# Two layers of linear attention and routed experts on one core: layer 1's attention with one stretch of 64x64 products a step

## The diff under test

TensorE's order in a step is now: keys, turns of normalised rows if any, queries, outputs turned, the product with Wo (odd steps) and the logits, keys turned, values; then inter, scores, update, intra with nothing between them. For that the product with Wo and the logits go to free columns of banks 4 and 5, the fourth head pair's update goes to bank 1, and the turned outputs get a second buffer. VectorE's sum at mid-tile has a semaphore of its own, so that inter waits for it and not for the sum at the tile's end. The bounds of GpSimd's indirect DMAs are moved into registers once.

```diff
+    def bound(self, name, last):
+        register = self.pool.alloc_register(name)
+        self.pool.reg_mov(register, last)
+        return self.pool.snap(register, min_val=0, max_val=last)
...
-                bounds_check=NSLOT - 1, oob_is_err=False).then_inc(S["dma_sent"], 16)
+                bounds_check=self.slots_bound, oob_is_err=False).then_inc(S["dma_sent"], 16)
...
     def inter_tensor(self, i):
...
-        pe.wait_ge(S["c_state"], 2 * i + 2)
...
+        if self.last_tile(i):
+            pe.wait_ge(S["c_state"], 2 * i + 2)
+        else:
+            pe.wait_ge(S["c_state"], 2 * i + 1)
+            pe.wait_ge(S["c_mid"], self.mids(i))
...
     def update_tensor(self, i):
...
-        pe.wait_ge(S["c_Sm"], max(0, i))
+        if i:
+            pe.wait_ge(S["c_state"], 2 * i)
+        if i < 2:
+            pe.wait_ge(S["c_Sm"], i)
+        else:
+            pe.wait_ge(S["c_KTc"], i + 1)
...
     def l1_tensor(self):
...
+            if i % 8 == 5 and i >= 8:
+                self.tiles_turned(self.xn1, "c_xn3", i // 8 - 1, [("c_state", 2 * i + 1)])
+            if i % 8 == 7 and i // 8 + 2 < NGRP:
+                self.tiles_turned(self.xn1, "c_xn1", i // 8 + 2, [("c_state", 2 * i + 1)])
             if 8 <= i and i // 8 + 1 < NGRP:
                 self.queries_block(i // 8 + 1, i % 8)
...
             if known(i - 1):
                 self.outputs_turned(i - 1)
+            if i in self.OUTPUT_AT:
+                self.output1_tensor(self.OUTPUT_AT[i])
+            if i in self.LOGITS_AT:
+                self.logits_tensor(self.LOGITS_AT[i], [])
...
-            if known(i):
-                self.scores_tensor(i)
-                self.inter_tensor(i)
...
+            self.inter_tensor(i)
+            self.scores_tensor(i)
...
             if known(i + 1):
                 self.update_tensor(i + 1)
-            if known(i):
-                self.intra_tensor(i)
+            self.intra_tensor(i)
...
+    def mid_three(self, i):
+        v, S = self.dve, self.S
+        v.wait_ge(S["c_U"], i + 1)
+        if (i // 2) % TB == 0:
+            ins = v.tensor_copy(self.state_part(self.mid), self.bank[6][:, 0:390])
+        else:
+            ins = v.tensor_tensor(self.state_part(self.mid), self.bank[6][:, 0:390], self.state_part(self.state[i % 3]),
+                                  ALU.add)
+        ins.then_inc(S["c_state" if self.last_tile(i) else "c_mid"], 1)
...
             if known(i):
-                self.state_three(i)
+                self.mid_three(i)
+                self.new_three(i)
+            if i in self.OUTPUT_AT:
+                self.output1_vector(self.OUTPUT_AT[i])
+            if i in self.LOGITS_AT:
+                self.logits_vector(self.LOGITS_AT[i])
```

More of the change, by code:

```diff
@@ L314, in l0_gpsimd @@
         self.sent = 0
+        self.slots_bound = self.bound("slots_bound", NSLOT - 1)
         g.memset(self.empty[:, :, 0:D], 0.0)
@@ L1141, in experts_gpsimd @@
         g, S = self.pool, self.S
+        self.rows_bound = self.bound("rows_bound", 2 * NT * P - 1)
         g.wait_ge(S["dma_zeroed"], 2 * B * 16)
@@ L1164, in send_outputs @@
             ap=self.row[:, e % 4, a:a + 1], axis=0), in_=self.ey[:, e % 2, a, :], in_offset=None,
-            bounds_check=2 * NT * P - 1, oob_is_err=False).then_inc(self.S[done], 16)
+            bounds_check=self.rows_bound, oob_is_err=False).then_inc(self.S[done], 16)
     FIRST = (slice(0, 3), slice(3, ST))
@@ L1357, in first_slots_vector @@
             v.wait_ge(S["e_tr"], k + 1)
-            v.tensor_copy(self.xeT[:, 0, 0, cols], got).then_inc(S["e_xh"], 1)
-            v.wait_ge(S["e_xh"], k + 1)
+            self.slots_rounded = self.vs.did(v.tensor_copy(self.xeT[:, 0, 0, cols], got))
+            v.wait_ge(self.vs.sem, self.slots_rounded)
             v.tensor_tensor(self.xeT[:, 0, 1, cols], got, self.xeT[:, 0, 0, cols].bitcast(F32), ALU.subtract
@@ L1366, in slots_high @@
         v.wait_ge(S["e_up"], 2 * NB * max(0, e - 1))
-        v.tensor_copy(self.xeT[:, e % 2, 0, :], self.turned_slots()).then_inc(S["e_xh"], 1)
+        self.slots_rounded = self.vs.did(v.tensor_copy(self.xeT[:, e % 2, 0, :], self.turned_slots()))
     def turned_slots(self):
@@ L1373, in slots_low @@
         v, S, i = self.dve, self.S, e % 2
-        v.wait_ge(S["e_xh"], e + 2)
+        v.wait_ge(self.vs.sem, self.slots_rounded)
         v.tensor_tensor(self.xeT[:, i, 1, :], self.turned_slots(), self.xeT[:, i, 0, :].bitcast(F32), ALU.subtract
@@ L1473, in l1_buffers @@
         self.O = sb("a_o", [P, 2, PH, DH])
-        self.oT1 = sb("a_ot", [P, HD // P, P])
+        halves = sb("a_ot", [P, HD // P, P])
+        spare = self.h3T[:, (NT - G4) * P:].rearrange("p (m t) -> p m t", t=P)
+        self.oT1 = [[halves[:, 0:PH, :], spare], [halves[:, PH:, :]] * 2]
         self.hT1 = sb("a_ht", [P, G4 * P])
@@ L1572, in outputs_turned @@
         pe.wait_ge(S["c_On"], i + 1)
-        pe.wait_ge(S["c_state"], min(4 * NT, 2 * i + 3))
+        if i == 0:
+            pe.wait_ge(S["c_state"], 3)
         for q in range(2):
@@ L1590, in scores_tensor @@
         pe.wait_ge(S["c_OTc"], i)
+        if i == 0:
+            pe.wait_ge(S["c_state"], 1)
         for j in range(PH):
@@ L1597, in scores_tensor, with output_home, logits_home, fourth_home @@
         ins.then_inc(S["c_S"], 1)
+    OUTPUT_AT = {2 * n + 3: n for n in range(NT - 1)}
+    LOGITS_AT = {8 * m + 15: m for m in range(NGRP - 1)}
+    def output_home(self, n):
+        return self.bank[1][:, 0:D] if n == NT - 1 else self.bank[4][:, 512 - D:512]
+    def logits_home(self, m):
+        return self.bank[1][:, D:D + G4 * E1] if m == NGRP - 1 else self.bank[5][:, 512 - G4 * E1:512]
+    def fourth_home(self, i):
+        return self.bank[3 if i < 2 else 1]
+    def last_tile(self, i):
+        return (i // 2) % TB == TB - 1
+    def mids(self, i):
+        return i + 1 - 2 * (i // (2 * TB))
     def inter_tensor(self, i):
@@ L1607, in inter_tensor @@
         pe.wait_ge(S["c_Qr"], i + 1)
-        pe.wait_ge(S["c_state"], 2 * i + 2)
+        if i == 0:
+            pe.wait_ge(S["c_Qp"], 2 * 8)
+        if self.last_tile(i):
[4 more added lines that the diff above has]
+        if i in self.OUTPUT_AT:
+            pe.wait_ge(S["c_x"], self.OUTPUT_AT[i] + 1)
+        if i in self.LOGITS_AT:
+            pe.wait_ge(S["c_lg"], self.LOGITS_AT[i] + 1)
         for j in range(PH):
@@ L1631, in update_tensor @@
                 j, t = (s + 3 * r) % PH, slice(r * DH, (r + 1) * DH)
-                bk, at = (6 + r, j * 130) if j < 3 else (3, r * 130)
+                home, at = (self.bank[6 + r], j * 130) if j < 3 else (self.fourth_home(i), r * 130)
                 if not last and (j, r) == (3, 0):
@@ L1635, in update_tensor @@
                 for q in range(2):
-                    ins = pe.matmul(self.bank[bk][q * DH:(q + 1) * DH, at:at + 130], Kb[t, 2 * j + q, :],
+                    ins = pe.matmul(home[q * DH:(q + 1) * DH, at:at + 130], Kb[t, 2 * j + q, :],
                                     Vr[t, 2 * j + q, :, :].rearrange("p k d -> p (k d)"), start=True, stop=True)
@@ L1654, in intra_tensor, with output1_tensor @@
         ins.then_inc(S["c_I"], 1)
-    def output1_tensor(self, n, before):
+    def output1_tensor(self, n):
         pe, S, b = self.pe, self.S, n // TB
@@ L1660, in output1_tensor @@
             pe.wait_ge(S["c_Wog"], b + 1)
-        self.bank1_read(before)
         for m in range(HD // P):
-            ins = pe.matmul(self.bank[1][:, 0:D], self.oT1[:, m, :], self.Wog[b % 2][:, m, :], start=(m == 0),
+            ins = pe.matmul(self.output_home(n), self.oT1[m // PH][n % 2][:, m % PH, :], self.Wog[b % 2][:, m, :], start=(m == 0),
                             stop=(m == HD // P - 1))
@@ L1682, in logits_tensor @@
             n = m * G4 + t
-            ins = pe.matmul(self.bank[1][:, D + t * E1:D + (t + 1) * E1], self.h3T[:, n * P:(n + 1) * P], self.Wr[:],
+            ins = pe.matmul(self.logits_home(m)[:, t * E1:(t + 1) * E1], self.h3T[:, n * P:(n + 1) * P], self.Wr[:],
                             start=True, stop=True)
@@ L1708, in l1_tensor @@
             self.first_queries(1, j)
-        bank1 = [("c_KTc", 1)]
         for i in range(steps):
@@ L1718, in l1_tensor @@
                 self.outputs_turned(i - 1)
+            if i in self.OUTPUT_AT:
+                self.output1_tensor(self.OUTPUT_AT[i])
+            if i in self.LOGITS_AT:
+                self.logits_tensor(self.LOGITS_AT[i], [])
             if known(i + 1):
-                self.keys_turned1(i + 1, bank1)
-                bank1 = [("c_KTc", i + 2)]
+                if i == 0:
+                    read = [("c_KTc", 1)]
+                elif i == 1:
+                    read = [("c_h1", 3), ("c_hl", 3)]
+                else:
+                    read = [("c_state", 2 * i + 1)]
+                if i % 8 == 5 and i >= 8:
+                    read = [("c_h3", i // 8)]
+                if i % 8 == 7 and i // 8 + 2 < NGRP:
```

(75 more changed lines are left out.)

## The computation

```python
# layer 1, B=4, T=1024, D=128, 16 heads of 64; written as a scan over tokens
Q, K, V = x @ Wq + bq, x @ Wk + bk, x @ Wv + bv
Qp, Kp = relu(Q), relu(K)
Qc, Qs, Kc, Ks = Qp * cos, Qp * sin, Kp * cos, Kp * sin
def step(carry, inp):
    S_cos += kc[:, None] * v[None, :];  S_sin += ks[:, None] * v[None, :]
    z_cos += kc;  z_sin += ks
    num = qc @ S_cos + qs @ S_sin
    den = max(sum(qc * z_cos + qs * z_sin), 1e-6)
    return num / den
x = x + ga * (out @ Wo + bo)
logits = (layernorm(x) * (1 + cb) + sb) @ router_w    # then top 2 of 16 experts
# layer 0's experts: token rows are scattered to slots of their expert
buf = zeros(E * capacity + 1, d).at[flat_idx].set(src)
```

## Where the time went without the edit

| | |
|---|---|
| profiled execution's own time | 866.0 us |
| span of the profile | 864.7 us |
| PE busy (span) | 813.1 us (94%) |
| DVE, ACT, POOL busy | 609.7, 432.3, 396.9 us |
| PE busy of 300 to 720 us | 418.59 of 420 |
| DVE busy of 300 to 720 us | 295.23 |
| inter, x64 records, in the chain | 0.94 us |
| routing operations of VectorE: L2486, L2489, mean | 976 ns, 578 ns |
| the other routing operations on 128x64, mean | 0.22 us |

### Its profile

How to read it: one execution, slowest core, us unless ns; L and a number is a source line. 1 busy time by engine, 2 the same in 40 slices (tenths; PEclk the granted TensorE clock), 3 DMA queues, 4 the chain that set the end, 5 groups by cost and what they waited for, 6 DMA issues and landing times.

```text
span 864.7 us, 32577 instructions
## 1 busy us (share of the span) xinstructions
PE 813.1 (94%) x13678; PEld 702.5 (81%) x13678; DVE 609.7 (71%) x1775; ACT 432.3 (50%) x944; POOL 396.9 (46%) x399
## 2 busy tenths in 40 slices
PE   6999974599997899999999999999999999999998
PEld 5777854599996688888888888888888888878887
DVE  7888884576545766665686775876776776858865
ACT  6555532544434655556466464565555464433322
POOL 4358887225464644644455555447443442500000
PEclk9999995599998999999999999999999999999999
DMA  9723100524413000000100001100000000027861
GB/s 297 252 79 148 34 28 11 172 82 135 125 48 107 27 3 3 27 4 3 52 3 3 28 4 31 25 4 3 4 3 3 5 3 3 4 59 145 156 135 38
DMA packets 67904, 49.66 MB, mean 57 GB/s; under 512 B 5297, under 2 KB 62784, under 8 KB 67376
## 3 DMA queue, kind: packets, MB, share of 16 engines
q1 hardware_dynamic: 64288, 42.41, 18.1%
q0 software_dynamic: 3328, 5.16, 1.8%
q10 hardware_dynamic: 144, 0.02, 0.0%
HBM read 33.20 MB, written 16.10 MB: 57 GB/s over the span
## 4 chain that ended last, share of the span: by engine, by line
PE 78%; DVE 7%; issue 6%; POOL 5%; ACT 3%; DMA 1%; POOLq 0%; DVEq 0%; ACTq 0%; SPq 0%
PE psum L1531 11%; PE psum L1636 8%; PE psum L1663 7%; PE psum L1217 7%; PE psum L1614 7%; PE psum L2294 6%; PE psum L1595 5%; PE psum L1566 5%; PE psum L2312 4%; POOL disp L307 4%; PE psum L1651 3%; PE psum L1577 3%; PE psum L1549 3%; PE psum L1252 3%; POOL sb_l_y L231 1%
## 5 line engine op out<-in xcount | busy, mean ns | idle before, releaser
L2192 POOL TENSOR_TENSOR sb_a_qr<-sb_h,sb_a_csq 128x512 f32<-128x512 f32 x64 | 81.4, 1294 | 113.6 <-PE psum L1636 107.8
L2192 POOL TENSOR_TENSOR sb_a_qr<-sb_a_qp,sb_a_csq 128x512 f32<-128x512 f32 (+1 forms) x64 | 72.3, 1152 | 115.9 <-PE psum L1636 115.9
L1531 PE MATMUL psum<-sb_wkv,sb_a_hs 128*128 128x512 f32 x384 | 122.6, 428 | 1.0 <-ACT sb_a_hs L1982 0.7
L1790 ACT ACTIVATE sb_a_vr<-sb_a_va,sb_consts 128x520 f32<-128x520 f32 x128 | 86.4, 726 | 4.9 <-DVE sb_a_va L2052 4.2
L307 POOL DMA_INDIRECT disp<-sb_h,sb_slot x64 | 68.2, 1066 | 24.1 <-issue 17.5
L1531 PEld LDWEIGHTS psum<-sb_wkv,sb_a_hs 128*128 128x128 f32 x384 | 63.8, 191 | 13.2 <-ACT sb_a_hs L1982 1.1
L1636 PE MATMUL psum<-sb_a_vr,sb_a_kb 64*64 64x130 f32 x1920 | 72.7, 277 | 0.8 <-issue 0.8
L2073 DVE TENSOR_TENSOR sb_a_mid<-psum,sb_a_state 128x130 f32<-128x130 f32 x112 | 47.3, 423 | 36.2 <-PE psum L1636 36.1
L1614 PE MATMUL psum<-sb_a_mid,sb_a_qr 64*64 64x65 f32 x2048 | 70.7, 218 | 0.0
L1163 POOL DMA_INDIRECT chosen<-sb_m_h3t,sb_e_row x40 | 40.4, 1009 | 64.3 <-ACTq L1331 49.7
L1767 ACT ACTIVATE sb_h<-psum,sb_cols 128x512 f32<-128x512 f32 x32 | 22.0, 688 | 90.3 <-PE psum L1566 90.3
(11 more groups left out here) (283 smaller groups left out, 1939.6 us busy)
## 6 DMA issues: line engine op xcount, KB each, us to landing
sb_h<-turned SPq DMA_DIRECT2D x32, 256.0 KB, 5.3
sb_e_w<-in_w SPq DMA_DIRECT2D x24, 256.0 KB, 3.1
chosen<-sb_empty SPq DMA_DIRECT2D x8, 512.0 KB, 6.0
sb_a_g<-chosen SPq DMA_DIRECT2D x12, 256.0 KB, 3.3
disp<-sb_empty SPq DMA_DIRECT2D x4, 650.0 KB, 10.0
sb_e_x<-disp SPq DMA_DIRECT2D x7, 325.0 KB, 5.3
sb_a_wo<-in_wo SPq DMA_DIRECT2D x4, 512.0 KB, 5.0
out<-sb_x SPq DMA_DIRECT2D x7, 256.0 KB, 3.9
```

Source lines behind the costliest of these rows:

```text
L1531: ins = pe.matmul(self.values_bank(i) if kv else self.bank[0], hs[:, part, at:at + P], self.Wkv[ws][:, h, w], start=(k == 0), stop=(k == 2))
L1790: ins = act.activation(self.Vr[i % 2][:, :, k, :], self.Va[i % 3][:], ACT.Copy, scale=self.c[("cos1", "sin1")[k]][:, n:n + 1])
L2192: ins = g.tensor_tensor(self.Qr[i % 2][:, k, :, t], qp, rows(self.csQ[:, k, c * P + t.start:(c + 1) * P], PH), ALU.mult)
```

## Timing with the edit

Change in run time: +5.2%.

The changed kernel takes 914.84 us (median; 909.83 to 918.98). Its ratio to the kernel before is 1.0522, with a 95% interval of 1.0495 to 1.0549: 46 us slower (914.84 against 868.6, the median of ten executions of the kernel before). The profiled execution took 915.81 us, with a span of 914.5.

A forecast was written before the change was run, and what follows sets the result against it. The prediction took TensorE's own chain of products in layer 1's attention to bound the kernel. Its sum: 868 - 7 (switches) - 2 (registers) + 18 (stalls) + 2 (masked scores) = 879 us, range 862 to 887.

The forecast's parts named there:

- TensorE would stop being always busy and start waiting for VectorE's output: In layer 1's attention TensorE never rests, so a loss must be a new wait of TensorE; stalls put at 18 us.
- Such a step stalls by 0.45 us: From the scores' end to the end of the outputs' turn TensorE needs 3.56 us, VectorE 4.0; 18 us in all.
- 21 us less a third: Stalls from step 16 on: 3.5 us per eight steps, six times, less perhaps a third if signals overlap better: 18.
- The operations of 976 and 578 ns as a fixed cost of 1.6 us: From step 16 on, the one step in each eight that starts with these VectorE operations stalls about 1.6 us.
- Gain from fewer switches, 7 us: In layer 1's attention, TensorE saves 0.2 us for each of 31 output products and 0.1 for some 12 moved turns.
- Bounds in registers, 2 us: GpSimd's scatters stand 0.30 us apart; a bound kept in a register saves about a fifth, 0.06 times 27.
- Masked scores just in time, 2 us: In the attention, masked scores arrive just in time for the products reading them; a loss of 2 us for all steps.

## Afterwards

### Why the prediction was wrong

It forecast 879 us in a range up to 887. The direction and the place were right, the size was not.

**Main cause.** The change made VectorE's small routing operations run beside GpSimd's products, and those with two inputs in SBUF then waited for GpSimd's to end. 35 of them were slow, 30.6 us in excess of 0.22 us each from step 16 on, against 3.8 us before. TensorE waited for the outputs that came behind them, 33.8 us before their turn against 1.5. With GpSimd's products started later, and nothing else touched, the changed kernel took 880.33 us and not 914.84: 34.5 of the 46 us. In TensorE's time in the attention these were 27.3 us of idle time and 7.0 of busy time.

**TensorE would stop being always busy and start waiting for VectorE's output: right.** With the scores second, only the update (about 1 us) stands between them and the products that read the masked scores, and the outputs come late. Swapping the products with the state and the scores back alone gave 871.13 us.

**"Such a step stalls by 0.45 us", 18 us in all: the step that failed.** It took each routing operation at 0.22 us, its duration in a step in which no GpSimd product ran beside them. But GpSimd's two products of a step are released by the end of the update. Before, the update ended about 2.0 us after VectorE had begun to mask the scores in odd steps, and 3.9 us after it in even ones, when these operations were over. After the change it ended 0.8 us after it, so 2.5 us of GpSimd's work fell on them. The prediction looked at what VectorE had to do in that time and not at what the earlier update would start on GpSimd. The term came out as 33.8 us of waits and a lost clock, not 18.

With the collision removed by the later start, the stall was 7.6 us in 22 waits, 0.35 each. With 0.22 us for each turn that waited (0.66 in place of 0.44) this is an estimated 12 us. So the plain count of operations was priced a little low for a step (0.57 against 0.45) and too high in sum. The sum has a slip of its own: 21 us less a third is 14, not 18. With 14 the forecast would have been 875 us, further off.

**The operations of 976 and 578 ns as a fixed cost of 1.6 us: wrong for the first, and the hint was there.** The first one has the size of an operation that took 229 ns. Its mean was made of four times about 1.17 us, beside an addition of GpSimd, and one of 0.22 us beside nothing. After the change it took 219 ns while others took its place; the second took 578 ns both times. The Trainium skill, page "SBUF — State Buffer", section "Who interferes with whom", says that a VectorE instruction with two SBUF inputs contends with a GpSimd instruction that reads SBUF, and that a reduction does not. The traces agree: two-input operations beside the products took 0.88 to 1.29 us on 128x64 or 128x68 elements, the one-input reduction between them 220 ns. One kind of row differs, and there the measurement decides: with the routing operations moved, five two-input operations started during a GpSimd operation of 1.04 us on only 128x4 elements, which reads SBUF too, and took 0.22 us. Not every GpSimd operation that reads SBUF held VectorE up here.

**Lost clock: not priced.** In the changed kernel's attention the granted clock fell to the lower level four times, with four of the six stops of 2.2 us. In one of these stretches it was 0.51, and a turn took 1.12 us where turns after as long a stop at full clock took 0.66. With GpSimd later it stayed at 1.00, and TensorE's busy time in the attention was 472.0 us and not 478.9.

**Gain from fewer switches, 7 us: the price held, the gain did not arrive.** In the large stretch the product with Wo takes 1.79 us instead of 1.98, near the forecast of 1.76. But other groups grew: the products of masked scores with values from 0.57 us to 0.63, the update from 0.94 to 0.99. With GpSimd later, TensorE's busy time in the attention is 472.0 us, as in the kernel before. And TensorE waited 20 times for nothing the trace names, 9.6 us in all against 1.6, mostly near the end of an even step's 64x64 products. In the first 16 steps, which have no routing operations and are 2.8 us slower and not faster, these waits are 3.3 us against 0.2.

With the scores first the busy time fell by 14.3 us and the waits were 18.8 us, so nothing was gained. With the product with Wo back among the 64x64 products there were five of them, 6.3 us, and the kernel took 872.02 us, no less. So the waits come often with the single stretch. In the profiles of all six kernels (before, changed and the four experiments) each of the 88 such waits ended 1.2 to 1.6 us after a 16 KB packet of instructions had landed. This points to a late supply of instructions; no run that changed the supply shows it.

**Bounds in registers, 2 us: nothing.** The scatters still stand 0.30 us apart; the idle time in front of the 64 was 17.5 us for no named cause and is 17.8. That a register saves a fifth was an estimate that no run bears out.

**Masked scores just in time, 2 us: too low.** TensorE's products idled 0.8 us for them, but its weight loads waited for them 60 times, and the 60 groups behind took 0.06 us longer each, an estimated 3.6 us more.

### What to carry to other kernels

Before moving work of one engine, ask what the moved group releases on the others, and lay those engines' timelines over each other: here the update ended 1.1 us (odd steps) and 3.1 us (even steps) earlier in VectorE's work, and started GpSimd beside it. Duration is no property of an instruction alone: if one of several like operations takes four times as long in the profile, look at each of its cases and at what ran beside it before using either number. A start that is earlier than its reader needs can be delayed; one wait of that kind was worth 34.5 us here.

### What the runs showed of the hardware

- A 128x64 two-input VectorE operation that starts while one of GpSimd's products of about 1.3 us on 128x512 elements runs ends about with that product (1.28 and 1.21 us in place of 0.22), and the next one waits for the next product. A GpSimd operation of 1.04 us on 128x4 elements did not hold such an operation up (0.22 us, five times).
- 64x64 loads and products back to back can run into waits of 0.15 to 1.7 us with no named cause. With the single stretch they came mostly 378 matmul records apart, two steps of this kernel. All 88 in six kernels ended 1.2 to 1.6 us after a 16 KB instruction packet had landed.
- A bound from a register made an indirect scatter neither faster nor slower: 0.97 us and 0.30 us to the next, both times.
- A stop of TensorE of 2.2 us can cost more than itself: with four of six the granted clock fell from 1.00 to about 0.5 for a while, and TensorE's busy time in the attention was 7.0 us higher than in the same kernel with GpSimd's products later.
